# The output projection of a per-head attention as three products of 16-bit parts

**Profile.** One profiled execution on the slowest core, in us unless ns is written; L12 is line 12 of the kernel. 1 busy time (PEld: TensorE's weight loads), 2 busy tenths in 40 slices (PEclk: granted clock), 3 DMA queues, 4 the chain that ended last, 5 costly groups with the idle time before them and its releaser, 6 DMA issues.

```text
span 133.6 us, 3282 instructions; the slowest of 8 cores (131.7 to 133.6 us)
## 1 busy us (share of the span) xinstructions
PE 122.5 (92%) x1166; PEld 95.1 (71%) x1166; DVE 91.5 (68%) x283; ACT 104.7 (78%) x296; POOL 69.7 (52%) x86
## 2 busy tenths in 40 slices
PE   6993999879999989889999958999999999999992
PEld 2362755446346657769888747899899999989992
DVE  0759398588460896758768886387666896756783
ACT  4166586889887881997998973899979999988950
POOL 0008997599849997999897972049700000000000
PEclk9999599999999999999999999999999999999999
DMA  4991068999700000000000000000000000100001
GB/s 116 224 291 74 0 166 199 345 264 310 295 0 0 2 5 0 0 0 2 5 2 0 5 0 0 0 5 0 5 0 0 0 7 0 44 2 0 5 0 39
DMA packets 4352, 8.07 MB, mean 60 GB/s; under 512 B 616, under 2 KB 1392, under 8 KB 4336
## 3 DMA queue, kind: packets, MB, share of 16 engines
q1 hardware_dynamic: 4336, 7.86, 19.9%
HBM read 7.60 MB, written 0.26 MB: 59 GB/s over the span
## 4 chain that ended last, share of the span: by engine, by line
PE 72%; POOL 12%; ACT 5%; issue 5%; DVE 4%; DVEq 0%; POOLq 0%; ACTq 0%
POOL pr L393 7%; PE ps L667 6%; PE ps L669 5%; PE ps L668 5%; PE ps L623 5%; PE ps L625 5%; PE ps L624 5%; PE ps L617 4%; PE ps L439 4%; PE ps L518 4%; PE ps L575 3%; PE ps L586 3%; PE ps L600 3%; PE ps L544 3%; PE ps L432 2%
## 5 line engine op out<-in xcount | busy, mean ns | idle before, releaser
L893 ACT ACTIVATE pr<-ps,nmax 128x128 f32<-128x128 f32 x64 | 22.7, 382 | 5.2 <-DVE nmax L1137 5.2
L949 ACT ACTIVATE kT<-ps,cols_sb 128x256 f32<-128x256 f32 x44 | 17.2, 475 | 2.8 <-PE ps L625 2.6
L393 POOL TENSOR_TENSOR pr<-pr,prec 128x512 f32<-128x512 f32 x16 | 16.7, 1044 | 3.0 <-DVE prec L1145 2.8
L625 PE MATMUL ps<-xhi,w1lo 128*128 128x256 f16 x64 | 17.4, 273 | 0.0
L624 PE MATMUL ps<-xlo,w1hi 128*128 128x256 f16 x64 | 17.4, 272 | 0.0
L623 PE MATMUL ps<-xhi,w1hi 128*128 128x256 f16 x64 | 17.4, 272 | 0.0
L1247 DVE TENSOR_TENSOR kT<-kT 128x1024 f16<-128x1024 f32 x10 | 12.2, 1223 | 5.6 <-ACT kT L963 5.6
L667 PE MATMUL ps<-w2hi,kT 128*128 128x128 f16 x88 | 15.3, 219 | 0.1
L668 PE MATMUL ps<-w2lo,kT 128*128 128x128 f16 x88 | 15.3, 219 | 0.0
L669 PE MATMUL ps<-w2hi,kT 128*128 128x128 f16 x88 | 15.3, 219 | 0.0
L1137 DVE TENSOR_REDUCE nmax<-ps 128x4 f32<-128x512 f32 x16 | 10.8, 678 | 5.8 <-PE ps L575 5.8
(11 more groups left out here) (161 smaller groups left out, 343.6 us busy)
## 6 DMA issues: line engine op xcount, KB each, us to landing
w1raw<-w SPq DMA_DIRECT2D x8, 256.0 KB, 8.3
w2raw<-w SPq DMA_DIRECT2D x8, 256.0 KB, 9.1
wk_sb<-wk SPq DMA_DIRECT2D x1, 512.0 KB, 7.5
wv_sb<-wv SPq DMA_DIRECT2D x1, 512.0 KB, 8.7
wq_sb<-wq SPq DMA_DIRECT2D x1, 512.0 KB, 7.9
wo_sb<-wo SPq DMA_DIRECT2D x1, 512.0 KB, 10.3
wa_sb<-wa SPq DMA_DIRECT2D x2, 192.0 KB, 5.4
rows_sb<-rows SPq DMA_DIRECT2D x1, 320.0 KB, 7.9
```

What stands on the lines that cost most here:

```text
L393: pool.tensor_tensor(pv, pv, prec[:, u % 4, :].unsqueeze(2).to_broadcast([P, 4, P]), ALU.mult).then_inc(c_norm, 1)
L625: return pe.matmul(dst, wl, ah, start=False, stop=True)
L893: ins = act.activation(blk(pr[:, u % 4, :], a), blk(bank(u % 4), a), ACT.Exp, scale=-1.0, bias=nmax[:, u % 4, a:a + 1], accum_out=psums[:, ...
L949: act.activation(hid[s % 3][:, c, :], bank(L1[c])[:, 0:HALF], ACT.Gelu, scale=1.0 / W1SCALE, bias=cols[:, C_MB1 + k:C_MB1 + k + 1]).then_i ...
```

**Timings so far.**

- time, median of 3 runs (lowest to highest): 135.02 us (134.85 to 136.06)
- span of the profiled execution: 133.6 us (all cores 131.7 to 133.6)
- TensorE matmuls busy: 122.5 us, 92%
- ScalarE busy: 104.7 us, 78%
- VectorE busy: 91.5 us, 68%
- GpSimd busy: 69.7 us, 52%
- chain that ended last, TensorE's share: 72%
- TensorE busy from 88 to 128 us: 40.00 of 40.00 us

**Task.**

```python
xn = _layernorm(x, ln_gamma, ln_beta)
q = (xn @ w_q).reshape(B, SQ, 16, 64)
k, v = jnp.split(context @ w_kv, 2, axis=-1)      # each reshaped to 16 heads of 64
scores = jnp.einsum('bqhd,bkhd->bhqk', q * SCALE, k)
attn = jax.nn.softmax(scores, axis=-1)
out = jnp.einsum('bhqk,bkhd->bqhd', attn, v).reshape(B, SQ, INNER)
out = out @ w_out + b_out                         # the output projection, (.., 1024) @ (1024, 128)
return out * jnp.tanh(gate[0])
...
# fourth stage: 8 experts, two weighted per token
h = jax.nn.gelu(jnp.einsum('btd,edh->bteh', x, W1) + b1, approximate=False)
eo = jnp.einsum('bteh,ehd->bted', h, W2) + b2
```

**Modification.**

`wo` is scaled by 256 and split into float16 parts ahead of the loop: the upper ones by ScalarE, the lower ones by VectorE. `copy_o` writes float16 upper parts; a new `lower_o` on VectorE reads the PV bank again and writes what is left as float16. `project` makes three float16 matmuls for each float32 one, and waits, as does the next `values`, for `lower_o`. In the loop `lower_o(n - 1)` stands last in VectorE's pass n, after `copy_p(2n + 1)`; the last, `lower_o(7)`, stands behind `gap(0)` and `split_h(0)`. Two upper parts of an expert (5) move into the loop where those of 6 stood, those of 6 where those of 7 stood, and GpSimd makes the upper parts of expert 7.

```diff
         vC = sb("vC", [P, CH, N])
         pr = sb("pr", [P, 4, N])
         pts = sb("pts", [P, 4, N])
-        oT = sb("oT", [P, 2, CH, P])
+        oThi = sb("oThi", [P, 2, CH, P], F16)
+        oTlo = sb("oTlo", [P, 2, CH, P], F16)
+        wohi = sb("wohi", [P, CH, P], F16)
+        wolo = sb("wolo", [P, CH, P], F16)
         nmax = sb("nmax", [P, 4, 4])
         psums = sb("psums", [P, 4, 4])
         prec = sb("prec", [P, 4, 4])
...
         w2lo = sb("w2lo", [P, E, HID], F16)
         EARLY = slice(E - 2, E)
         wkhi, wklo, wvhi, wvlo = [w[:, EARLY, :].rearrange("p e n -> p (e n)") for w in (w1hi, w1lo, w2hi, w2lo)]
-        spare = oT[:, 0].rearrange("p c n -> p (c n)").bitcast(F16)
+        spare = oThi[:, 0].rearrange("p c n -> p (c n)")
         ctxhi, ctxlo = spare[:, 0:N], spare[:, N:2 * N]
         xhi = sb("xhi", [P, N], F16)
         xlo = sb("xlo", [P, N], F16)
...
 
         NF = CH + 2 * J
         NORM_D = 3
-        E_C = E - 2
+        E_C = E - 3
 
         block = ctx.enter_context(nc.Block())
...
             def scale_w2(e):
                 return own.did(pool.tensor_scalar(w2raw[:, e, :], w2raw[:, e, :], float(W2SCALE), 0.0, ALU.mult, ALU.add))
 
-            MADE = tuple(range(1, E))
+            MADE = tuple(range(1, E - 1))
 
             def split_steps(e):
                 pool.wait_ge(ld_e[e], 32)
...
                 pe.wait_ge(c_tc, 2 * n + 2)
                 if n >= 1:
 
-                    pe.wait_ge(c_o, n)
+                    pe.wait_ge(c_lo, n)
                 else:
                     pe.wait_ge(q_copy1, CH // 2)
                 for a in range(4):
...
 
             def project(n):
                 j, g = divmod(n, 2)
-                pe.wait_ge(c_o, n + 1)
+                pe.wait_ge(c_lo, n + 1)
                 if n == 0:
-                    pe.wait_ge(ld_wo, 16)
+                    pe.wait_ge(wo_lo, 1)
                 if j >= 1 and g == 0:
 
                     pe.wait_ge(x_c, j)
...
 
                     pe.wait_ge(d_lgs, 1)
                 for c in range(4 * g, 4 * (g + 1)):
-                    ins = pe.matmul(blk(bank(OUT), j % JP), oT[:, j % 2, c, :], wo[:, c, :], start=(c == 0), stop=(c == CH - 1))
+                    dst = blk(bank(OUT), j % JP)
+                    pe.matmul(dst, oThi[:, j % 2, c, :], wohi[:, c, :], start=(c == 0), stop=False)
+                    pe.matmul(dst, oThi[:, j % 2, c, :], wolo[:, c, :], start=False, stop=False)
+                    ins = pe.matmul(dst, oTlo[:, j % 2, c, :], wohi[:, c, :], start=False, stop=(c == CH - 1))
                 if g == 1:
                     ins.then_inc(c_out, 1)
...
                 pe.wait_ge(d_gate, p + 1)
 
                 if p == 0:
-                    pe.wait_ge(c_o, UNITS)
+                    pe.wait_ge(c_lo, UNITS)
                 else:
                     pe.wait_ge(d_b2a, 1)
                 for i in range(JP):
...
                 if j >= 2 and g == 0:
 
                     act.wait_ge(c_out, j - 1)
-                act.activation(oT[:, j % 2, 4 * g:4 * g + 4, :].rearrange("p c n -> p (c n)"), bank(PV), ACT.Copy,
+                act.activation(oThi[:, j % 2, 4 * g:4 * g + 4, :].rearrange("p c n -> p (c n)"), bank(PV), ACT.Copy,
                                scale=tgate[:, 0:1]).then_inc(c_o, 1)
 
             def upper(p):
                 act.wait_ge(turned, J * NORM_D + JP * (p + 1))
                 act.activation(pair(xhi, p), bank(TURN_D[p])[:, HALF:N], ACT.Copy).then_inc(d_hi, 1)
 
-            upper_w1(4)
-            upper_w2(4)
+            act.wait_ge(ld_wo, 16)
+            for half in range(2):
+                part = slice(CH // 2 * half, CH // 2 * (half + 1))
+                act.activation(wohi[:, part, :], wo[:, part, :], ACT.Copy, scale=float(WOSCALE)).then_inc(wo_hi, 1)
             for c in range(2, CH - 2):
                 copy_q(c)
                 if c == 3:
                     copy_x_c(1)
-            upper_w1(5)
-            upper_w2(5)
+            upper_w1(4)
+            upper_w2(4)
             exps(0)
             exps(1)
             for n in range(UNITS - 1):
                 exps(2 * n + 2)
-                if 1 <= n <= 2 * (E - E_C):
+                if 1 <= n <= 2 * (E - 1 - E_C):
                     e, half = divmod(n - 1, 2)
                     (upper_w2 if half else upper_w1)(E_C + e)
                 if 1 <= n < UNITS - 2:
...
                 dve.wait_ge(c_out, j + 1)
                 if j == 0:
                     dve.wait_ge(bias_c, 1)
-                dve.tensor_tensor(blk(x, j), blk(x, j), blk(bank(OUT), j % JP), ALU.add).then_inc(x_c, 1)
+                dve.scalar_tensor_tensor(blk(x, j), blk(bank(OUT), j % JP), 1.0 / WOSCALE, blk(x, j), ALU.mult,
+                                         ALU.add).then_inc(x_c, 1)
                 dve.wait_ge(x_c, j + 1)
                 moments([j])
+
+            def upper_o(n):
+                j, g = divmod(n, 2)
+                dve.wait_ge(c_pv, n + 1)
+                dve.tensor_scalar(oThi[:, j % 2, 4 * g:4 * (g + 1), :], bank(PV).rearrange("p (a n) -> p a n", n=P),
+                                  tgate[:, 0:1], None, ALU.mult).then_inc(c_o, 1)
+
+            def lower_o(n):
+                j, g = divmod(n, 2)
+                part = slice(4 * g, 4 * (g + 1))
+                dve.wait_ge(c_o, n + 1)
+                if j >= 2 and g == 0:
+
+                    dve.wait_ge(c_out, j - 1)
+                dve.scalar_tensor_tensor(oTlo[:, j % 2, part, :], bank(PV).rearrange("p (a n) -> p a n", n=P), tgate[:, 0:1],
+                                         oThi[:, j % 2, part, :], ALU.mult, ALU.subtract).then_inc(c_lo, 1)
 
             def norm_d(p):
...
 
             copy_q0(0)
             copy_q0(1)
+            for half in range(2):
+                part = slice(CH // 2 * half, CH // 2 * (half + 1))
+                dve.wait_ge(wo_hi, half + 1)
+                lower = dve.scalar_tensor_tensor(wolo[:, part, :], wo[:, part, :], float(WOSCALE), wohi[:, part, :], ALU.mult,
+                                                 ALU.subtract)
+            lower.then_inc(wo_lo, 1)
             maxima(0)
             copy_q0(CH - 2)
             maxima(1)
...
                 go_on(steps, 0)
                 reciprocal(2 * n + 2)
                 copy_p(2 * n + 1)
-            def copy_o(n):
-                j, g = divmod(n, 2)
-                dve.wait_ge(c_pv, n + 1)
-                dve.tensor_scalar(oT[:, j % 2, 4 * g:4 * (g + 1), :], bank(PV).rearrange("p (a n) -> p a n", n=P),
-                                  tgate[:, 0:1], None, ALU.mult).then_inc(c_o, 1)
-
+                lower_o(n - 1)
             u = 2 * UNITS - 4
             maxima(u + 2)
             reciprocal(u + 1)
...
             go_on(steps)
             copy_p(u)
             reciprocal(u + 2)
-            copy_o(UNITS - 3)
+            upper_o(UNITS - 3)
             copy_p(u + 1)
+            lower_o(UNITS - 3)
             reciprocal(u + 3)
             copy_p(u + 2)
...
 
             split_x(0)
             copy_p(u + 3)
+            lower_o(UNITS - 2)
             update_c(J - 2)
...
 
             gap(0)
             split_h(0)
+            lower_o(UNITS - 1)
             gates(0)
             split_h(1)
             update_c(J - 1)
```

More of the change, by code:

```diff
@@ L47 @@
 W2SCALE = 256
+WOSCALE = 256
 SCALE_A = P ** -0.5
@@ L225, in build @@
         f_mm, f_copy, q_mm, q_copy, q_copy0, q_mm1, q_copy1, tg_ok = map(sem, ("f_mm", "f_copy", "q_mm", "q_copy", "q_copy0", "q_mm1", "q_copy1", "tg_ok"))
-        c_s, c_max, c_exp, c_rec, c_norm, c_t, c_tc, c_pv, c_o, c_out, bias_c, x_c = map(sem, (
-            "c_s", "c_max", "c_exp", "c_rec", "c_norm", "c_t", "c_tc", "c_pv", "c_o", "c_out", "bias_c", "x_c"))
+        c_s, c_max, c_exp, c_rec, c_norm, c_t, c_tc, c_pv, c_o, c_lo, c_out, bias_c, x_c = map(sem, (
+            "c_s", "c_max", "c_exp", "c_rec", "c_norm", "c_t", "c_tc", "c_pv", "c_o", "c_lo", "c_out", "bias_c", "x_c"))
+        wo_hi, wo_lo = map(sem, ("wo_hi", "wo_lo"))
         e_hi, e_split, d_hi, d_lo, d_x32, d_lg, d_lgs, d_gap, d_tanh, d_gate, d_gt, d_gtc, d_b2, d_b2a = map(sem, (
```

**Forecast.** TensorE was taken to bound the kernel where the change acts, packed from 88 us to the end. The terms 0.15 + 0.98 - 0.2 made about 0.9 us more: 135.9 us predicted, between 134.8 and 136.9.

**After the run.** Change in run time: +1.5%.

The kernel became slower: 137.83 us (median of 4 runs, 135.83 to 138.53) beside 134.96 us (4 runs, 134.85 to 136.06); the ratio of times is 1.0153, with a 95% interval of 1.008 to 1.0225. The prediction was 135.9 us, in 134.8 to 136.9.

The account below looks back on a forecast made before the run.

Parts of the forecast that it names:

- The split of wo would fall into idle time: Ahead of the loop: splitting wo falls into idle time; no term for it in the sum.
- In the loop the cheaper matmuls would turn into a wait for lower_o: Attention's loop: project waits for lower_o, so a pass keeps its length or gains 0.05 us; 0.0 to 0.3 us lost.
- The last projection would wait behind the first split of the experts: End of the attention: the last lower_o stands behind split_h, so the first layer after the last projection starts 0.98 us late.
- Packed TensorE would carry that to the end: From 88 us on TensorE is packed, so the first layer's 0.98 us delay reaches the end.
- expert 7's upper parts fall into idle time: Expert 7's upper parts, made on GpSimd, fall into idle time; no term for it in the sum.
- One projection ahead of the experts would give 0.2 back: Tail of the loop: the one projection before the last two gives about 0.2 us back.
- saving of 2.6 us in eight projections: All eight units: project costs 0.33 us less in each, 2.6 us in all, if nothing new were waited for.

**Why the prediction was wrong.**

The direction was right, slower, but the size was less than half of what was measured. On cores whose TensorE kept its full clock the stretch from the first `scores` matmul to the end grew from 91.30 to 93.36 us, by 2.06, and 0.9 were predicted; in times, 137.83 us for 135.9. The 2.06 us would give 137.0. The rest lies in the time of the slowest core, which in three of the four executions after the change had TensorE at half clock for 3.4 us (in 10 of 20 executions before it some core did); the prediction had no term for that.

- **The split of wo would fall into idle time: this step failed.** The prediction put this at nothing. VectorE was idle there, GpSimd was not. The two subtractions for the lower part of `wo`, both inputs in SBUF, took 2.77 us, and beside them two GpSimd operations took 1.61 and 1.05 us instead of 1.16 and 0.62. GpSimd had only 0.1 us of idle time up to its first normalisation of the probabilities, which TensorE waits for, and so the first `turn_p` came 6.26 us after the first scores and not 5.49. With zeros written in place of that lower part it came at 5.49 again, and the stretch to the end shrank from 93.36 to 92.67 us. The Trainium skill's page "SBUF — State Buffer", in its section "Who interferes with whom", says that a VectorE instruction with two SBUF inputs contends with a GpSimd instruction that reads SBUF; the trace agrees. `lower_o`, which reads one input from PSUM, slowed nothing on GpSimd: its normalisation beside it took 1.04 us before and after.
- **In the loop the cheaper matmuls would turn into a wait for lower_o: right, and under-sized.** `project` (the output projection of one unit) shrank from 1.00 to 0.68 us, as counted, and starts 0.43 us later after the turning ahead of it, where 0.36 were counted: `lower_o`, the making of the lower part, was put at 0.65 us, from the copy of the same shape, and took 0.74. So a pass grew from 4.23 to 4.34 us, in the three passes that don't wait for GpSimd. Up to the last `scores` this cost 0.34 us where 0.15 were counted.
- **The last projection would wait behind the first split of the experts: right.** 0.98 us were counted between the last layer ahead of it and the first behind it, and 1.03 measured.
- **Packed TensorE would carry that to the end: right for this kernel, but with another wait hidden behind it.** With the last `lower_o` put ahead of that split, the first layer behind the projections came 1.13 us earlier, but the end only 0.41 (92.95 us). The upper parts of expert 7, moved to GpSimd, stand ahead of the second pair's `rstd` (reciprocal deviation) there; that delays VectorE's combine of the experts, and TensorE stalled for it. In the kernel as changed this second wait is hidden by the first, and costs nothing. So the step that expert 7's upper parts fall into idle time held only by luck, through the other wait: with them back on ScalarE as well the stretch was 92.21 us and not 92.95.
- **One projection ahead of the experts would give 0.2 back: it gave 0.05.** The projection itself took 0.67 us and not 0.90, as counted, but the last turning of probabilities ahead of it, which waits for GpSimd in either kernel, came 8.43 us after the last `scores` and not 8.26. With `lower_o` left out it came as late (8.45), and this part gave 0.01.

In sum: 0.77 + 0.34 - 0.05 + 1.03, about 2.1 us. Of what the 0.9 us predicted lacked, 0.77 are the step that failed, 0.19 the loop, 0.15 the projection ahead of the experts and 0.05 the last one.

The prediction's saving of 2.6 us in eight projections, if nothing new were waited for, was itself too high by the trace of before: the last two took 1.79 us together, or 0.90 each and not 1.00, so that the three behind the loop save 0.23 each, and all eight about 2.3. Its sum does not use the 2.6.

The main cause of the measured outcome is that the lower parts of the projection's input are made by VectorE on the way from `values` to `project`. With `lower_o` left out, and TensorE's work the same, the stretch was 91.10 us instead of 93.36, 2.26 us shorter, and the time 1.0029 of before (0.9993 to 1.0065). The second cause is the lower part of `wo`: 0.69 us, with zeros in its place. Against both stand only 1.3 us that the 16-bit matmuls saved on the path without `lower_o`, of some 2.3 in all eight projections: the three others stand where TensorE waits for GpSimd anyway. The account closes: 91.30 + 0.77 - 1.3 + 0.38 is 91.1 us, as measured without `lower_o`. The 0.38 is a stall of TensorE that the trace puts behind GpSimd's work on expert 7; in that kernel this was not tested by an edit.

**What to carry to other kernels.**

Splitting an operand for cheaper matmuls puts an operation between its producer and the matmul. Sum the chain (here copy, split, product) against the period of the loop before counting what the matmuls save: 0.32 us saved a pass against 0.74 us of VectorE ahead of it made the pass 0.11 longer. Where an operation goes into an idle stretch of VectorE, look at what GpSimd does in that stretch and who waits for it; here it was 0.77 us. The trace of before had shown the effect elsewhere, as told below. And a wait that is taken away may only show the next one; move single operations and look at the end, not at the wait. Where the slowest core's time carries disturbances as large as the effect, compare a stretch on undisturbed cores: here they agreed within 0.2 us.

**What the runs showed of the hardware that was not expected.**

- GpSimd's operations grew by 0.45 and 0.43 us beside VectorE's subtractions from SBUF, as above; the two subtractions took 2.77 us together, where the two zero fills took 0.55. Before the change, in the fourth stage, GpSimd's operations took 1.59 us for 0.62 and 2.14 for 1.16 beside VectorE's splits of the hidden layer, also with both inputs in SBUF.
- Reading PSUM and a 16-bit tensor and writing 16 bits, `scalar_tensor_tensor` of 128x512 took 0.74 us, the copy of the same shape to float32 0.69 and the scaling with one input 0.71.
- In 10 of 20 executions before the change and in 3 of 4 after it some cores had TensorE at half clock (0.50 granted, the 1.2 GHz level) for 3.4 us, others of the same execution not at all. In the profiled executions of all kernels it began at 11.7 to 13.2 us, at 76.6 to 80.1 us, or in the last us, where the end cut it short; the one before the change had all three. On the profiled core after the change (windows of 1 us, busy time of each engine, then the granted clock):

```profile
79.00:80.00 1.00, 0.79 (x7) 0.58 (x9) 1.00 (x4) 0.43 (x2) 1.00 (x1) 1.00 0.00 0
80.00:81.00 1.00, 1.00 (x14) 1.00 (x14) 1.00 (x3) 0.00 (x0) 1.00 (x2) 0.56 0.00 0
81.00:82.00 1.00, 1.00 (x8) 0.67 (x5) 0.03 (x1) 0.36 (x1) 0.04 (x1) 0.50 0.00 0
```

TensorE had waited 1.03 us for GpSimd just ahead of it, up to 78.98, and 0.21 us for `lower_o`, up to 79.85. Cores of the same execution that kept their clock had the same two waits. On that core the stretch took 94.75 us (135.9 less 41.15) and not 93.36: 1.4 us that are in the time of the slowest core, and in neither cause above.
